# Four graph layers and an LSTM smoother: two sets of state tiles, the residual return spread over the next turn, and x kept in DRAM for the LSTM stage

### Which function is being tuned?

```python
h = relu(layernorm(x)); x = x + L0(h, adj)      # graph convolution, batch norm
h = relu(layernorm(x)); x = x + L1(h, adj)      # edge attention
h = relu(layernorm(x)); x = x + L2(h, adj)      # spectral filter by eigenvectors
h = relu(layernorm(x)); x = x + L3(h, adj)
# L3:
h = relu(adj @ (h @ Wg0 + bg0)); h = relu(adj @ (h @ Wg1 + bg1))
for p in 1..4:                                   # windows of p nodes
    wins = h[:, :nw*p].reshape(B*nw, p, 128)     # nw = 128 // p
    h[:, p-1::p] = last hidden state of an LSTM with weights p over wins
return h
```

### What was edited?

The state tiles exist twice and turns use them in alternation. ScalarE makes the upper halves of turn i+1 during the step `PREPARE` of turn i (the second step of the windows of two nodes), and GpSimd the lower halves right behind. The transposes back of turn i-1 are cut into four parts (half of the batches, lane) of 8 transposes, which use the bank of the forget gate and stand between the one-node steps of turn i; so do VectorE's additions. In the one-node steps ScalarE and VectorE start the next unit's work between the operations of one unit. `x` is written to DRAM during the graph layers, and 1 MB of it is loaded into one of two tiles for each turn. The hardware loops over the turns become eight copies in a row. The removed lines stand in the kernel above.

```diff
+        @block.sync
+        def _(sp):
+            with sp.Fori(0, PAIRS) as k:
+                sp.wait_ge(S["var2"], k + 1)
+                sp.dma_start(rest[:, bass.ds(of_pair(k, 0), PAIR * CH)], x[:, bass.ds(of_pair(k, 0), PAIR * CH)]).then_inc(x_kept, 16)
+            sp.wait_ge(x_kept, 16 * PAIRS)
...
-    X = [[sb(f"X{part}{l}", [P, W], F32R) for part in ("hi", "lo")] for l in range(LLANES)]
+    tiles = [[[sb(f"X{part}{l}_{t}", [P, W], F32R) for part in ("hi", "lo")] for l in range(LLANES)] for t in range(2)]
+    xr = [sb(f"xr{t}", [P, LLANES * W]) for t in range(2)]
...
+    UNITS = [(k, l) for k in range(2) for l in range(LLANES)]
...
+    def part_of(i, half, l):
+        return i * (2 * LLANES) + half * LLANES + l + 1
     def states(i, l):
-        return big[:, bass.ds(i * (LLANES * W) + l * W, W)]
+        return big[:, i * (LLANES * W) + l * W:i * (LLANES * W) + (l + 1) * W]
+    def X(i, l, part):
+        return tiles[i % 2][l][part][:, :]
...
+                if k == 0:
+                    p.wait_ge(in_ready, at(i, l, LLANES))
+                    if i:
+                        p.wait_ge(acts_ready, num(i - 1, K - 1, l))
+                elif s or skip == 1:
+                    p.wait_ge(acts_ready, num(i, k - 1, l))
+                else:
+                    p.wait_ge(hidden, num(i, k - 1, l))
+                for q in gates:
+                    if k == PREPARE and q == GATE["f"] and i:
+                        p.wait_ge(res, part_of(i - 1, 1, l))
+                    of_states(q, 0, 0)
+                    of_states(q, 1, 0)
...
+            def returned(i, half, l):
+                if half:
+                    p.wait_ge(res, part_of(i, 0, l))
+                else:
+                    p.wait_ge(hidden_lo, num(i, K - 1, l))
+                for b in range(LB // 2):
+                    for part in range(2):
+                        last = nc.tensor.matmul(G[l][:, GATE["f"], b * P:(b + 1) * P], X(i, l, part)[:, half * LB // 2 + b:W:LB], identr[:, :],
+                                                start=(part == 0), stop=(part == 1))
+                last.then_inc(back, 1)
             p.wait_ge(ident_ready, 1)
+            for i in range(LTURNS):
+                for u, (k, l) in enumerate(UNITS):
+                    of_window(i, k, l)
+                    if i and u:
+                        half, lane = UNITS[u - 1]
+                        returned(i - 1, half, lane)
+                for k in range(2, K):
                     for l in range(LLANES):
+                        of_window(i, k, l)
+                        if i and k == 2 and l == 0:
+                            returned(i - 1, 1, 1)
+            for half, l in UNITS:
+                if not half:
+                    p.wait_ge(acts_ready, num(LTURNS - 1, K - 1, l))
+                returned(LTURNS - 1, half, l)
...
+            def upper(i, l):
+                if i > 1:
+                    a.wait_ge(back, part_of(i - 2, 1, l))
+                nc.scalar.activation(X(i, l, 0), states(i, l), ACT.Copy).then_inc(cut, 1)
             def turn(i):
+                def made(k, l):
+                    a.wait_ge(ig_made, num(i, k, l))
+                    gate("i", l, CH, 1)
+                def rest(k, l):
+                    gate("g", l, CH, 1).then_inc(ig_ready, 1)
+                    a.wait_ge(gates_ready, num(i, k, l))
+                    if k:
+                        a.wait_ge(hidden_lo, num(i, k - 1, l))
+                    gate("o", l, CH, 1).then_inc(acts_ready, 1)
+                def curved(k, l):
+                    a.wait_ge(cell_ready, num(i, k, l))
+                    nc.scalar.activation(c[l][:, :], c[l][:, :], ACT.Tanh).then_inc(tanh_ready, 1)
+                for u, (k, l) in enumerate(UNITS):
+                    made(k, l)
+                    if u:
+                        curved(*UNITS[u - 1])
+                    rest(k, l)
+                curved(*UNITS[-1])
...
+                        if k == PREPARE and i < LTURNS - 1:
+                            upper(i + 1, l)
+            for l in range(LLANES):
+                upper(0, l)
+            for i in range(LTURNS):
                 turn(i)
+        @block.gpsimd
+        def _(pool):
+            for i in range(LTURNS):
+                for l in range(LLANES):
+                    pool.wait_ge(cut, at(i, l, LLANES))
+                    nc.gpsimd.tensor_tensor(X(i, l, 1), states(i, l), X(i, l, 0).bitcast(F32), ALU.subtract).then_inc(in_ready, 1)
         @block.vector
         def _(v):
             link = Link(v, step)
+            def returned(i, half, l):
+                v.wait_ge(back, part_of(i, half, l))
+                if not half and not l:
+                    v.wait_ge(x_back[i % 2], 16 * (i // 2 + 1))
+                first = l * W + half * (W // 2)
+                xs = xr[i % 2][:, first:first + W // 2]
+                nc.vector.tensor_tensor(xs, xs, G[l][:, GATE["f"], :], ALU.add).then_inc(res, 1)
...
+                nc.vector.tensor_tensor(hi, o, tc, ALU.mult).then_inc(hidden, 1)
+                if between is not None:
+                    between()
+                link(nc.vector.tensor_tensor(full, o, tc, ALU.mult))
+                v.wait_ge(hidden, num(i, k, l))
+                nc.vector.tensor_tensor(lo, full, hi.bitcast(F32), ALU.subtract).then_inc(hidden_lo, 1)
+            def turn(i):
+                cell(i, *UNITS[0])
+                for u, (k, l) in enumerate(UNITS):
+                    outer(i, k, l, (lambda: cell(i, *UNITS[u + 1])) if u + 1 < len(UNITS) else None)
+                    if i and u:
+                        half, lane = UNITS[u - 1]
+                        returned(i - 1, half, lane)
+                for k in range(2, K):
+                    for l in range(LLANES):
+                        cell(i, k, l)
+                        outer(i, k, l)
+                        if i and k == 2 and l == 0:
+                            returned(i - 1, 1, 1)
...
+            def load(i):
+                sp.dma_start(xr[i % 2][:, :], rest[:, i * (LLANES * W):(i + 1) * (LLANES * W)]).then_inc(x_back[i % 2], 16)
+            load(0)
+            load(1)
+            for i in range(LTURNS):
                 for l in range(LLANES):
+                    sp.wait_ge(res, part_of(i, 1, l))
+                    sp.dma_start(out[i * (LLANES * LB) + l * LB:i * (LLANES * LB) + (l + 1) * LB, :, :].rearrange("b n d -> n b d"),
+                                 xr[i % 2][:, l * W:(l + 1) * W].rearrange("p (b d) -> p b d", b=LB)).then_inc(stored, 16)
+                if i + 2 < LTURNS:
+                    sp.wait_ge(stored, 16 * LLANES * (i + 1))
+                    load(i + 2)
```

More of the change, by code:

```diff
@@ L1293, in _, with layers @@
                 last.then_inc(moved, 1)
-def layers(nc, T, N, B, lane, sb, sem):
+def layers(nc, T, N, B, lane, sb, sem, rest):
     x, big = T["x"], T["big"]
@@ L1303, in layers @@
     S = {n: sem(f"p5_{n}") for n in names}
-    step = sem("p5_step"); hot_ready = sem("p5_hot"); upper = sem("p5_upper"); cut = sem("p5_cut")
+    step = sem("p5_step"); hot_ready = sem("p5_hot"); upper = sem("p5_upper"); cut = sem("p5_cut"); x_kept = sem("p5_x_kept")
     DTr = sb("DTr", [P, E], F32R)
@@ L1504, in _, with lstms @@
             piped(p, 3, [(0, "vg"), (0, "y"), (0, "o"), (1, "g"), (1, "m"), (1, "w"), (1, "u"), (0, "o read"), (2, "a"), (2, "b"), (2, "c"), (2, "d")], run)
-def lstms(nc, T, pb, sb, sem, out):
-    x, big, ident = T["x"], T["big"], T["IAQ"][:, 0:P]
+        @block.sync
[4 more added lines that the diff above has]
+            sp.wait_ge(x_kept, 16 * PAIRS)
+def lstms(nc, T, pb, sb, sem, out, rest):
+    big, ident = T["big"], T["IAQ"][:, 0:P]
     Wx, Wh, bias = T["Wih"], T["Whh"], T["lbias"]
@@ L1524, in lstms @@
     K = len(plan)
-    step = sem("p6_step"); passed = sem("p6_passed"); in_ready = sem("p6_in"); gates_ready = sem("p6_gates"); acts_ready = sem("p6_acts")
+    PREPARE = 3
+    step = sem("p6_step"); in_ready = sem("p6_in"); gates_ready = sem("p6_gates"); acts_ready = sem("p6_acts")
     cell_ready = sem("p6_cell"); tanh_ready = sem("p6_tanh"); hidden = sem("p6_hidden"); back = sem("p6_back"); res = sem("p6_res"); stored = sem("p6_stored")
-    ig_made = sem("p6_ig_made"); ig_ready = sem("p6_ig"); f_ready = sem("p6_f"); hidden_lo = sem("p6_hidden_lo"); ident_ready = sem("p6_ident"); cut = sem("p6_cut")
-    per = (sum((3 if s else 1) for _, s, _, _ in plan) + K) * LLANES
+    ig_made = sem("p6_ig_made"); ig_ready = sem("p6_ig"); f_ready = sem("p6_f"); hidden_lo = sem("p6_hidden_lo"); ident_ready = sem("p6_ident"); x_back = [sem(f"p6_x_back{t}") for t in range(2)]; cut = sem("p6_cut")
     GATE = {"i": 0, "f": 1, "g": 2, "o": 3}
+    UNITS = [(k, l) for k in range(2) for l in range(LLANES)]
+    assert plan[PREPARE][:2] == (2, 1) and LTURNS % 2 == 0
     def view(t, skip, s, w1, nw):
@@ L1556, in _ @@
         @block.tensor
         def _(p):
-            p.wait_ge(ident_ready, 1)
```

(104 more changed lines are left out.)

### Where does the old version spend its time?

How to read it: one execution, slowest core, us unless ns; L and a number is a source line. 1 busy time by engine, 2 the same in 40 slices (tenths; PEclk the granted TensorE clock), 3 DMA queues, 4 the chain that set the end, 5 groups by cost and what they waited for, 6 DMA issues and landing times. The chain is left out here.

```text
span 2354.4 us, 36913 instructions
## 1 busy us (share of the span) xinstructions
PE 1854.2 (79%) x9124; PEld 1435.0 (61%) x9135; DVE 1722.6 (73%) x7337; ACT 1215.5 (52%) x2947; POOL 155.0 (7%) x351
## 2 busy tenths in 40 slices
PE   3688988988349930799928999998589888888898
PEld 3566766766224310565526777776488778778787
DVE  5899999999889878677566655654567667667666
ACT  0255555555228730566614555555456566555655
POOL 0001111110000000000011111110000000000000
PEclk6555555555559975899969999999799889889888
DMA  4100000000000000000000000000100000000000
GB/s 127 37 1 0 0 0 0 0 0 0 1 1 1 1 1 0 2 2 2 3 9 1 0 0 0 0 0 1 37 19 0 18 18 0 18 18 3 15 18 18
DMA packets 25914, 21.75 MB, mean 9 GB/s; under 512 B 2366, under 2 KB 21503, under 8 KB 25599
## 3 DMA queue, kind: packets, MB, share of 16 engines
q1 hardware_dynamic: 25854, 21.10, 3.1%
HBM read 12.18 MB, written 8.91 MB: 9 GB/s over the span
## 5 line engine op out<-in xcount | busy, mean ns | idle before, releaser
L1612 ACT ACTIVATE ls_g<-ls_gates,ls_lbias 128x256 f32<-128x256 f32 (+2 forms) x624 | 302.9, 564 | 94.2 <-PE ls_gates L1596 64.0
L1567 PE MATMUL ls_gates<-ls_Xhi,ls_Wih_hi 128*128 128x256 f32 (+2 forms) x624 | 220.6, 366 | 89.8 <-DVE ls_Xhi L1670 67.2
L1567 PE MATMUL ls_gates<-ls_Xhi,ls_Wih_lo 128*128 128x256 f32 (+2 forms) x624 | 213.5, 355 | 0.0
L1567 PEld LDWEIGHTS ls_gates<-ls_Xhi,ls_Wih_hi 128*128 128x128 f32 x624 | 129.4, 207 | 117.4 <-DVE ls_Xhi L1670 80.2
L1634 ACT ACTIVATE ls_g<-ls_c 128x256 f32<-128x256 f32 (+2 forms) x176 | 90.6, 515 | 139.0 <-DVEq L1658 79.5
L644 ACT ACTIVATE eig_mu<-eig_pS,tiny 128x1 f32<-128x1 f32 x126 | 33.1, 263 | 243.1 <-PE eig_pS L714 243.1
L1567 PE MATMUL ls_gates<-ls_Xlo,ls_Wih_hi 128*128 128x256 f32 (+2 forms) x624 | 147.7, 356 | 0.0
L1567 PEld LDWEIGHTS ls_gates<-ls_Xhi,ls_Wih_lo 128*128 128x128 f32 x624 | 129.7, 208 | 9.8
L1397 ACT ACTIVATE g_lane<-g_B 128x512 f32<-128x512 f32 x128 | 74.5, 594 | 115.2 <-PE g_B L1472 63.8
L721 PE MATMUL eig_pP<-IAQ,eig_u 128*128 128x128 f32 x252 | 94.7, 476 | 47.5 <-DVE eig_u L492 45.7
L686 PE MATMUL eig_pD<-big,L_W 128*128 (+1 forms) x256 | 122.7, 580 | 3.0 <-ACT eig_pD L612 3.0
(11 more groups left out here) (464 smaller groups left out, 5043.0 us busy)
## 6 DMA issues: line engine op xcount, KB each, us to landing
out<-x SPq DMA_DIRECT2D x16, 512.0 KB, 3.2
raw_Wih<-in_Wih SPq DMA_DIRECT2D x1, 1024.0 KB, 4.9
raw_Whh<-in_Whh SPq DMA_DIRECT2D x1, 1024.0 KB, 6.8
scratch<-g_lane SPq DMA_DIRECT2D x32, 16.0 KB
g_lane<-scratch SPq DMA_DIRECT2D x1, 512.0 KB, 3.8
L_W<-in_L_W SPq DMA_DIRECT2D x2, 128.0 KB
srow_i<-in_srow_i SPq DMA_DIRECT2D x1, 128.0 KB
Wqv<-in_Wqv SPq DMA_DIRECT2D x1, 128.0 KB
```

Of the source, the lines that this page charges most:

```text
L1567: return nc.tensor.matmul(G[l][:, q, 0:n].rearrange("p (w b) -> p w b", b=LB), Wx[w][:, w0 + q * P:w0 + (q + 1) * P], view(X[l][part][:, : ...
L1612: return nc.scalar.activation(g[l][GATE[q]][:, 0:n], G[l][:, GATE[q], 0:n], ACT.Tanh if q == "g" else ACT.Sigmoid, bias=bias[:, (skip - 1) ...
```

### What were the times without the change?

| | before |
|---|---|
| median of three runs | 2364.22 us |
| the profiled execution's own time | 2356.14 us |
| its span in the profile | 2354.4 us |
| PE, DVE, ACT, POOL busy | 79%, 73%, 52%, 7% |
| mean granted TensorE clock | 0.802 |
| LSTM stage, first state cut to last addition | 1663.6 to 2350.6 us |

### Faster or slower?

The kernel now needs 0.61% less time.

The kernel takes 2347.87 us (median of seven runs, 2343.51 to 2352.9), against 2364.22 us before in the same runs. The ratio is 0.9939, 95% interval 0.9923 to 0.9956. It is faster, by 16 us of the medians (14 us by the ratio) where 58 were forecast, and the time lies above the range of 2285 to 2330 us. The profiled execution took 2345.86 us.

What follows compares the result with a forecast made beforehand. The prediction saw a serial chain at the seven boundaries between the LSTM's eight turns; 7 x 8 = 56 us saved there plus about 2 us from the first turn's overlap gave 2306 us, between 2285 and 2330.

Steps and rivals of the forecast that it cites:

- 58 were forecast: Whole kernel: seven boundaries give 7 x 8 = 56 us, the first turn's overlap about 2 us.
- The boundary: Between LSTM turns: the two-node step starts 14 to 15 us after the last window instead of 23.4.
- 8 us per boundary: Seven turn boundaries: 8.5 to 9 us less each, about 1 us given back by the fourth part behind the two-node step.
- GpSimd's 2.37 us leaves the path: Turn boundary: GpSimd's lower half, 2.37 us, no longer lies on the serial path.
- The strongest way to the other side: One-node steps: transposes keep the clock at 0.50, 27.5 us against 25.5 before, kernel about 2380 us; chance of slower 0.05.
- the 2 us for the first turn's overlap: First LSTM turn: its overlap gives about 2 us, beside the seven boundaries' 56 us.
- The write of x to DRAM, its loads: Store of x and its loads: run beside compute and cost nothing on the path.

### Why the gain was a quarter of the forecast

**The boundary was read rightly.** The prediction said that with two sets of state tiles the two-node step would start 14 to 15 us after a turn's last window instead of 23.4; it starts 14.8 us after it. It put the net gain at 8 us per boundary; the trace shows 10.23 us off the way from a turn's last hidden state to the next turn's first (15.95 to 5.72 us), and 2.75 us given back in the one-node and two-node steps, where TensorE now does the transposes: 7.5 us.

**The step that failed is "GpSimd's 2.37 us leaves the path".** Before, the subtraction stood alone: in the boundary read for the forecast GpSimd worked from 2261.61 to 2263.98, and VectorE ran nothing between 2261.46 and 2264.07, its additions ending and starting just outside. The change moves it into the densest part of a turn, beside VectorE's chain, and there it shuts VectorE out: VectorE's 0.69 us operation, started 0.33 us after GpSimd, took 2.76 us and ended 0.54 us after it. That is 2.07 us more for one operation in each lane, 14 x 2.07 = 29 us in seven turns, as much as VectorE's busy time rose (30 us). Some of it falls into idle time: the step in which it happens takes 11.88 us instead of 8.61 in the last turn, which has no such subtraction. TensorE waits for these halves, is busy for only 4.7 of 10 us, and its granted clock is at 0.50 for about 10 us there in the turn shown, where it was for 3.4 us before the change; so the three-node steps behind begin slowly, and the next step takes 8.5 us on average instead of 7.8 in the last turn. The stretch of a turn from the second two-node step to the second three-node step costs 20.39 us instead of 16.02.

**This is the main cause, shown by taking it away.** With GpSimd's subtractions left out of the turns and all else kept, ScalarE's copies and the waits too, the kernel took 2314.07 us instead of 2347.87, 34 us less of the 42 us by which the forecast of 2306 was missed, and the stretch 16.32 us. In the traces the LSTM stage went from 677.7 to 642.4 us by it. With the same work on VectorE it took 2309.9 us, in eight GpSimd pieces 2314.86 us, and with each subtraction doubled 2361.67 us. So it is neither the work nor its place, but one long GpSimd instruction beside VectorE. A turn is 83.57 us with it and 78.5 us without it, by all three ways of avoiding it; before the change it was 85.29 us.

The Trainium skill's page "SBUF — State Buffer", section "Who interferes with whom", states this rule: a VectorE instruction with two SBUF inputs contends with a GpSimd instruction that reads SBUF, and whoever starts first holds the shared ports for the whole instruction while the other is blocked, not slowed. The trace agrees: 2.76 us instead of 0.69 beside one long instruction, and at most 0.95 us beside pieces of an eighth. The forecast had no such rival.

**The strongest way to the other side** in the prediction was that the clock stays at half speed through the one-node steps, for 2380 us. It did not happen: from 2171.5 to 2180.0 us in the trace after, in the one-node steps, the granted clock was 1.00; in the part of the turn that takes the transposes it was at half speed only around the start of the two-node steps (0.57 from 2180 to 2183 us).

**What is left.** Without the hold the kernel is at 2310 to 2315 us, 4 to 9 us above 2306. That it comes so near is in part luck: the forecast was counted from 2364.22 us, and the kernel before took 2359.13 us in the runs beside these, so the gain without the hold is 44 to 49 us where 58 were forecast. The traces say the same: the LSTM stage is 44 to 46 us shorter than its 687.0 us before. At each boundary 7.4 to 7.9 us came off, beside the 8 forecast, and 0.6 to 1.1 us a turn went again in the steps behind; the 2 us for the first turn's overlap did not come (from the first state cut to the second two-node step it took 33.1 us before and 33.6 us after). The steps behind the second three-node step took 31.07 us without lower halves and 30.28 us in pieces, against 30.27 before; in turns where they are longer, the granted clock is at half speed at the start of the four-node windows, after a wait of TensorE of 2.15 to 2.18 us, the same as before. Why the clock falls there in some turns and not in others was not tried.

The write of x to DRAM, its loads and the copied turns cost nothing that the trace shows: the LSTM stage begins at 1662.8 us instead of 1663.6, the loads are issued at least 98 us before the first addition that uses them, and no wait for them stands in the view of waits.

### What carries over to other kernels?

Before work is handed to GpSimd "off the path", look at what VectorE does in the same microseconds: if both read SBUF, GpSimd's whole instruction is a wait for VectorE's next two-input operation, and the trace shows it as a long, busy VectorE instruction, not as idle time, so look at the maximum of a group and not at its median. Put such work where VectorE is idle, cut it into short pieces, or give it to VectorE when its own time for it (here 1.22 us) is shorter than GpSimd's (2.55 us). All of VectorE's operations that were held here had two inputs; no run shows one with a single input. When a bubble is removed, ask what stood in it, and whom that work meets in its new place.

### What did the runs show of the hardware?

Cutting GpSimd's instruction into eight bounds VectorE's wait at 0.95 - 0.69 = 0.26 us per operation, though GpSimd itself then needs 5.35 us instead of 2.55 beside a busy VectorE (and 3.3 us beside an idle one). A wait of TensorE of 2.16 us ahead of the four-node windows was followed by a granted clock of 1.00 in the last turn before the change (2321.60 to 2323.00), and one of 2.15 us by 0.50 in the last turn after it (2311.00 to 2313.50, above), with the same matmuls around it. The waits, before and after, and the stretch before:

```profile
2321.61 0.39 PE L1567 MATMUL ls_gates<-ls_Xhi,ls_Wih_hi 128*128 128x256 f32 x1 [2.16 <-DVE ls_Xhi L1670]
...
2309.76 0.39 PE L1575 MATMUL ls_gates<-ls_Xhi,ls_Wih_hi 128*128 128x256 f32 x1 [2.15 <-DVE ls_Xhi L1747]
...
2321.60:2323.00 1.40, 1.40 (x9) 1.21 (x10) 1.21 (x3) 0.57 (x3) 0.00 (x0) 1.00 0.00 0
```
